# Attention's output stored as two halves by the attention stage, two squares on VectorE, the maxima's rows on ScalarE's queue

**Profiler page.** The page is one execution under the profiler, slowest core; times in us unless marked ns, Lnnn a source line. Parts: engine busy times, 40 slices in busy tenths (PEclk is TensorE's granted clock), DMA queues, the critical chain, the costliest instruction groups (busy, mean ns, idle before and its releaser), DMA issues. The chain is left out here.

```text
span 2044.8 us, 30296 instructions
## 1 busy us (share of the span) xinstructions
PE 1835.7 (90%) x9562; PEld 1186.4 (58%) x9562; DVE 1224.4 (60%) x2616; ACT 910.4 (45%) x1774; POOL 797.1 (39%) x716
## 2 busy tenths in 40 slices
PE   7999998799999999999999779888888889798886
PEld 6787877444444444444444357666666667576765
DVE  6556674767777777776777164546364545455563
ACT  2232332155555555555555444434353434444454
POOL 3100000222333232233333246656565555565665
PEclk9899999599999999999999889998999989998998
DMA  7464555634444444444442230100102020202000
GB/s 272 169 224 162 216 197 208 133 89 109 98 112 104 98 98 98 100 108 92 91 91 60 76 87 11 44 25 7 63 1 67 1 70 1 68 1 63 5 22 21
DMA packets 133916, 182.07 MB, mean 89 GB/s; under 512 B 12386, under 2 KB 62562, under 8 KB 133230
## 3 DMA queue, kind: packets, MB, share of 16 engines
q1 hardware_dynamic: 133742, 179.96, 31.5%
HBM read 109.13 MB, written 70.27 MB: 88 GB/s over the span
## 5 line engine op out<-in xcount | busy, mean ns | idle before, releaser
L1111 ACT ACTIVATE probsT<-ps_st 128x512 f32<-128x512 f32 (+3 forms) x768 | 349.4, 488 | 332.8 <-PE ps_st L991 327.0
L1517 PE MATMUL bank<-h_part,guT 128*128 128x512 f32 x1408 | 400.5, 407 | 25.8 <-ACT acc L1605 11.1
L1729 DVE SCALAR_TENSOR_TENSOR acc<-bank,gsc,acc 128x512 f32<-128x512 f32 x352 | 263.7, 749 | 261.7 <-ACT acc L1605 183.0
L1001 PE MATMUL ps_s<-kstack,qstack 96*128 96x512 f32 (+1 forms) x768 | 310.1, 437 | 26.6 <-DMA kstack<-k_hi 13.3
L1517 PEld LDWEIGHTS bank<-h_part,guT 128*128 128x128 f32 x1408 | 268.6, 194 | 108.7 <-ACT acc L1605 18.4
L1526 PE MATMUL ps_y<-dnT,act_part 128*128 128x512 f32 x1056 | 311.2, 408 | 20.8 <-POOL act_part L1440 10.6
L1134 DVE CUSTOM_DVE_ANT_0 ps_s<-ps_s,lower 128x384 f32<-128x384 f32 (+3 forms) x512 | 245.1, 510 | 134.9 <-PE ps_s L1001 129.6
L1447 POOL TENSOR_TENSOR acc<-acc,second 128x512 f32<-128x512 f32 x176 | 231.3, 1320 | 209.2 <-DVE acc L1729 208.0
L1001 PEld LDWEIGHTS ps_s<-kstack,qstack 96*128 96x128 f32 x768 | 142.9, 197 | 279.7 <-DVE mx L1134 110.2
L991 PE MATMUL ps_st<-qstack,kstack 98*128 98x512 f32 (+2 forms) x768 | 261.7, 361 | 0.0
L951 POOL TENSOR_SCALAR_AFFINE_SELECT probsT<-probsT 128x512 f32<-128x512 f32 x128 | 81.2, 634 | 433.9 <-ACT probsT L1111 433.9
(11 more groups left out here) (133 smaller groups left out, 1987.6 us busy)
## 6 DMA issues: line engine op xcount, KB each, us to landing
qstack<-q_hi SPq DMA_DIRECT2D x64, 256.0 KB, 4.3
kstack<-k_hi SPq DMA_DIRECT2D x64, 256.0 KB, 5.9
xh<-in_L_attn_x_dram SPq DMA_DIRECT2D x32, 256.0 KB, 4.1
q_hi<-qk_out SPq DMA_DIRECT2D x32, 256.0 KB, 2.1
q_lo<-qk_out SPq DMA_DIRECT2D x32, 256.0 KB, 2.5
k_hi<-qk_out SPq DMA_DIRECT2D x32, 256.0 KB, 2.0
k_lo<-qk_out SPq DMA_DIRECT2D x32, 256.0 KB, 2.3
v_rows<-v_out SPq DMA_DIRECT2D x32, 256.0 KB, 2.0
```

Of the source, the lines that this page charges most:

```text
L1001: ins = pe.matmul(ps_s[u % 2][:, a * width:(a + 1) * width], qstack[m % 2][0:STACK_K, h, i * P:(i + 1) * P], kstack[m % 2][0:STACK_K, h, f ...
L1111: act.activation(probsT[blk % RING][:, h, at:HALF], ps_st[u % RING][:, at:HALF], ACT.Exp).then_inc(exp_done, 1)
L1517: ins = pe.matmul(span.bank(unit)[:], guT[:, g, o:o + P], h_part[y][:, g, :], start=(y == 0), stop=(y == 1))
L1729: dve.scalar_tensor_tensor(out=a, in0=span.bank(unit)[:], scalar=gsc[:, o:o + 1], in1=a, op0=ALU.mult, op1=ALU.add).then_inc(dve_freed, 1)
```

**Old kernel.**

| | before |
|---|---|
| time, median of 3 runs | 2044.01 us (2041.38 to 2049.66) |
| profiled execution, its own time | 2046.56 us |
| its span | 2044.8 us |
| TensorE (PE) busy | 1835.7 us, 90% |
| VectorE (DVE) busy | 1224.4 us, 60% |
| ScalarE (ACT) busy | 910.4 us, 45% |
| GpSimd (POOL) busy | 797.1 us, 39% |
| ScalarE's exponentials of attention: busy, idle before | 349.4 us, 332.8 us |
| mean granted TensorE clock | 0.955 of full speed |

**Computes.**

```python
h = layernorm(x) * (1 + ca) + sa                     # x: 4 x 1024 x 512, mod: ca, sa, ga, cb, sb, gb per batch
q, k, v = h @ Wq, h @ Wk, h @ Wv                     # 16 heads of 32
s = einsum("bthd,bshd->bhts", q, k) * tril(ones(T, T))
attn = softmax(s / T ** 0.5)                         # masked places keep a score of 0
x = x + ga * (einsum("bhts,bshd->bthd", attn, v) @ Wo)
h = layernorm(x) * (1 + cb) + sb
gate, up = split(einsum("bsh,oh->bso", h, w_gate_up))    # fp4 weights with scales per group of 128, I = 1408
y = einsum("bsi,hi->bsh", silu(gate) * up, w_down)
out = x + gb * y / sqrt(mean(y * y) + 1e-6)
```

**Modification.** Attention makes both halves of its output (the high one by a ScalarE copy, the low one by a GpSimd subtraction) and stores two arrays; the feed-forward stage loads both straight into the matmuls' operands, the first two tiles a step ahead. The two maxima rows are sent by ScalarE's DMA queue rather than SyncE's. Residual rows and results are loaded and stored tile by tile. The output projections and the normalisation move one window earlier, the transposes go in the order 0, 2, 1, 3, and of four output squares two are taken from bn_stats on VectorE.

```diff
...
     dnT_dram = [nc.dram_tensor(f"dnT_{s}", (IC, P, D), F32).ap() for s in ("hi", "lo")]
-    attnT_dram = nc.dram_tensor("attnT", (NG, P, NTOK), F32).ap()
+    attnT_dram = [nc.dram_tensor(f"attnT_{s}", (NG, P, NTOK), F32).ap() for s in ("hi", "lo")]
...
-            MISC = {0: ("max", 1), 1: ("weight", 1), 5: ("max", 0), 6: ("weight", 0), 7: ("behind", 1), 9: ("behind", 0)}
+            MISC = {0: ("max", 1), 1: ("weight", 1), 5: ("max", 0), 8: ("weight", 0), 9: ("behind", 1), 10: ("behind", 0)}
...
-                def max_rows(m, half):
-                    for z in range(NPART):
-                        sp.dma_start(qstack[m % 2][MAX_ROW + z:MAX_ROW + z + 1, :, half * HALF:(half + 1) * HALF].bitcast(F32),
-                                     cT[z * GH:(z + 1) * GH, :].bitcast(F32)).then_inc(max_loaded[half], DMA)
                 def store(n, half):
                     b, g = n // NG, n % NG
                     sp.wait_ge(attn_done, 2 * n + half + 1)
-                    sp.dma_start(attnT_dram[g, :, b * T + half * HALF:b * T + (half + 1) * HALF], attn[:, half, :]).then_inc(attn_stored[half], DMA)
+                    for s, part in enumerate((total, rest)):
+                        sp.dma_start(attnT_dram[s][g, :, b * T + half * HALF:b * T + (half + 1) * HALF], part[half][:]).then_inc(attn_stored[half], DMA)
...
                 def add_masked(n, half):
                     pool.wait_ge(misc_read, misc_no(n, ("weight", 1)) + 1 if half else misc_no(n - 1, ("behind", 0)) + 1)
-                    wait(pool, attn_done, 2 * (n - 1) + half + 1)
+                    wait(pool, attn_stored[half], n * 2 * DMA)
...
                 def finish(n, half):
                     pool.wait_ge(inv_done, 2 * n + half + 1)
-                    pool.tensor_tensor(attn[:, half, :], attn[:, half, :], total[half][:], ALU.mult).then_inc(attn_done, 1)
+                    pool.tensor_tensor(attn[:, half, :], attn[:, half, :], total[half][:], ALU.mult).then_inc(attn_scaled, 1)
+                def low_attention(n, half):
+                    pool.wait_ge(attn_high, 2 * n + half + 1)
+                    pool.tensor_tensor(rest[half][:].bitcast(F32R), attn[:, half, :], total[half][:], ALU.subtract).then_inc(attn_done, 1)
...
                         if n >= 1 and blk == 2:
                             finish(n - 1, 1)
-                        if n >= 0 and blk == SHORT:
-                            add_masked(n, 1)
+                        if n >= 1 and blk == SHORT:
+                            low_attention(n - 1, 1)
                         if n >= 0 and blk == 6:
                             finish(n, 0)
-                        if n < STEPS - 1 and blk == 10:
+                            add_masked(n, 1)
+                        if n >= 0 and blk == 8:
+                            low_attention(n, 0)
+                        if n < STEPS - 1 and blk == 11:
                             add_masked(n + 1, 0)
                 finish(STEPS - 1, 1)
+                low_attention(STEPS - 1, 1)
...
                     if what == "max":
                         wait(act, max_loaded[1 - half], (n + 1) * NPART * DMA)
-                        ins = act.activation(cT[:], ps_misc[0:NPART * GH, :], ACT.Copy)
+                        act.activation(cT[:], ps_misc[0:NPART * GH, :], ACT.Copy).then_inc(misc_read, 1)
+                        act.wait_ge(misc_read, misc_no(n, key) + 1)
+                        m = n if half else n + 1
+                        for z in range(NPART):
+                            act.dma_start(qstack[m % 2][MAX_ROW + z:MAX_ROW + z + 1, :, half * HALF:(half + 1) * HALF].bitcast(F32),
+                                          cT[z * GH:(z + 1) * GH, :].bitcast(F32)).then_inc(max_loaded[half], DMA)
+                        return
                     elif what == "weight":
...
+                def high_attention(n, half):
+                    act.wait_ge(attn_scaled, 2 * n + half + 1)
+                    act.activation(total[half][:].bitcast(F32R), attn[:, half, :], ACT.Copy).then_inc(attn_high, 1)
...
+                        if n >= 1 and blk == 3:
+                            high_attention(n - 1, 1)
+                        if n >= 0 and blk == 7:
+                            high_attention(n, 0)
+                high_attention(STEPS - 1, 1)
...
-            WO_AT = 4
-            XHAT_AT = 9
+            WO_AT = 3
+            XHAT_AT = 8
+            TURNS = (0, 2, 1, 3)
...
                 def load_attn(n, a):
                     if a >= 2 or not isinstance(n, int) or n:
-                        sp.wait_ge(attn_lo, NT * n + a - 1)
+                        sp.wait_ge(x1_done, NT * n + a - 1)
                     fence(sp)
-                    sp.dma_start(attn_raw[a % 2][:], attnT_dram.rearrange("g p t -> p g t")[:, :, bass.ds((n * NT + a) * P, P)]).then_inc(attn_loaded[a % 2], DMA)
-                def load_x(n, i):
+                    for s in range(2):
+                        sp.dma_start(attn_part[s][a % 2][:].bitcast(F32), attnT_dram[s].rearrange("g p t -> p g t")[:, :, bass.ds((n * NT + a) * P, P)]).then_inc(attn_loaded[a % 2], DMA)
+                def load_x(n, i, a):
                     if not isinstance(n, int) or n:
-                        sp.wait_ge(o_stored, upto(o_stored, (n - 1) * DMA))
+                        sp.wait_ge(o_stored[a], upto(o_stored[a], (n - 1) * DMA))
                     fence(sp)
-                    sp.dma_start(x1[i][:], x_tok[bass.ds(n * TOK, TOK), :].rearrange("(a p) d -> p a d", p=P)).then_inc(x_loaded, DMA)
-                def store(t, i):
-                    sp.wait_ge(o_done, NT * t + NT)
+                    sp.dma_start(x1[i][:, a, :], x_tok[bass.ds((n * NT + a) * P, P), :]).then_inc(x_loaded[a], DMA)
+                def store(t, i, a):
+                    sp.wait_ge(o_done, NT * t + a + 1)
                     fence(sp)
-                    sp.dma_start(out_tok[bass.ds(t * TOK, TOK), :].rearrange("(a p) d -> p a d", p=P), x1[i][:]).then_inc(o_stored, DMA)
+                    sp.dma_start(out_tok[bass.ds((t * NT + a) * P, P), :], x1[i][:, a, :]).then_inc(o_stored[a], DMA)
                 def opening():
-                    load_attn(0, 0)
-                    load_attn(0, 1)
-                    load_x(0, 0)
+                    for a in range(2):
+                        load_attn(0, a)
+                        load_x(0, 0, a)
                     load_gate(GA, 0, ga_loaded)
-                    load_attn(0, 2)
-                    load_attn(0, 3)
+                    for a in range(2, NT):
+                        load_x(0, 0, a)
                     for at in range(NIB):
                         load_weight_rows(sp, dnT[1], dnT_dram[1], at, dn_in[1])
+                    for a in range(2, NT):
+                        load_attn(0, a)
+                    for a in range(2):
+                        load_attn(1, a)
...
-                    load_x(t + 1, 1 - i)
                     for a in range(NT):
+                        load_x(t + 1, 1 - i, a)
+                    for a in range(2, NT):
                         load_attn(t + 1, a)
-                    store(t, i)
+                    if not isinstance(t, int) or t + 2 < FSTEPS:
+                        for a in range(2):
+                            load_attn(t + 2, a)
+                    for a in range(NT):
+                        store(t, i, a)
...
-                def split(n, a):
-                    pool.wait_ge(attn_hi, NT * n + a + 1)
-                    fence(pool)
-                    pool.tensor_tensor(attn_part[1][a % 2][:], attn_raw[a % 2][:], attn_part[0][a % 2][:].bitcast(F32), ALU.subtract).then_inc(attn_lo, 1)
...
-                    pool.wait_ge(ss_done, NT * t + NT)
+                    pool.wait_ge(ss_done, 2 * t + 2)
                     fence(pool)
-                    pool.tensor_scalar(ms[:], ss[:], 1.0 / D, RMS_EPS, ALU.mult, ALU.add).then_inc(ms_self, 1)
-                    pool.wait_ge(ms_self, t + 1)
+                    pool.tensor_scalar(ms[:, 0:2], ss[:, 0:2], 1.0 / D, RMS_EPS, ALU.mult, ALU.add).then_inc(ms_self, 1)
+                    pool.wait_ge(meansq_done, 2 * t + 2)
+                    fence(pool)
+                    pool.tensor_scalar(ms[:, 2:4], ss[:, 2:4], 1.0, RMS_EPS, ALU.mult, ALU.add).then_inc(ms_self, 1)
...
-                    pe.wait_ge(attn_lo, NT * n + a + 1)
+                    pe.wait_ge(attn_loaded[a % 2], (2 * n + a // 2 + 1) * 2 * DMA)
...
-                    for k in range(KC):
+                    for k in TURNS:
...
-                def attention_high(span, n, a):
-                    act.wait_ge(attn_loaded[a % 2], (2 * n + a // 2 + 1) * DMA)
-                    if a >= 2:
-                        act.wait_ge(filled, span.full(("wo", a - 2)))
-                    fence(act)
-                    act.activation(attn_part[0][a % 2][:], attn_raw[a % 2][:], ACT.Copy).then_inc(attn_hi, 1)
...
                 def square(t, a):
```

(120 more changed lines are left out.)

**Effect.** The edit saved 2.5% of the run time.

The changed kernel takes 1993.35 us (median of four runs, 1991.35 to 1995.9) against 2045.93 us before (2041.38 to 2049.66): 52.6 us less, a ratio of 0.9745 with a 95% interval of 0.9726 to 0.9764. The profiled execution took 1992.96 us, its span 1991.2 us.

What follows compares the result with a forecast made beforehand. TensorE was taken to bound the kernel, at 90% of the span; 84 us off its path less 21 us of new costs gave a net 63 us and 1981 us, between 1952 and 2010 us.

Steps and rivals of the forecast that it cites:

- 84 us off the path: Feed-forward steps: 53.4 us of split waits, 16 for normalised rows, 10 of clock, 5 for transposes and squares.
- 21 us of new costs: Attention stalls 4 us, longer tail into the stores 3, waits in the feed-forward opening 8, waits for bank evictions 6.
- all of the 53.4 us: Before the output projections: TensorE's 53.4 us of waits for GpSimd's low half should go with both halves loaded ready-made.
- their 16 us: Before the transposes: normalised rows one window earlier save some 16 us, 24.7 less the opening's 8.1 us.
- clock term: First projection of seven feed-forward steps: without its wait it runs at higher clock, 7 x 1.4 = 10 us.
- 6 back in waits for evictions: Feed-forward steps: some of the freed time turns into waits for bank evictions, 6 us.
- my other 5 us: Feed-forward steps: new order of the transposes and squares shared with VectorE may give 5 us more.
- 11 us for it and the tail of attention: Feed-forward opening: TensorE's waits grow by 8 us behind weight loads and first residual; longer tail into the stores, 3 us.
- 4 us forecast: Attention: ScalarE's copies and GpSimd's subtractions fall on engines that idle a great deal, so only 4 us of stalls.
- The way to the other side: Attention: ScalarE's copy waits for GpSimd's scaling, stalling TensorE 2.5 us at 32 halves, 80 us, making 2061 us; slower 0.03.

**Why the prediction was right, and where it was not.**

The forecast was 1981 us, within 1952 to 2010 us, by 84 us off the path less 21 us of new costs; the kernel took 1993.35 us. The range and the direction held; two of the new costs were sized too small, by 18 us together, and the gain in the steps too, by 9 us. That these errors go against each other was luck.

- **The main cause: TensorE no longer waits for the split of attention's output.** Before, GpSimd made a tile's low half behind a whole window of other work, and TensorE stood 53.4 us in seven steps before the projections. With both halves loaded ready-made these waits are gone. With ScalarE's copy and GpSimd's subtraction put back in the feed-forward stage (fed by one of the two stored arrays, all else left changed), TensorE waited 36.9 us in the steps again and the kernel took 2035.7 us, 42 us more than with the change (1993.35 us) and only 10 us less than before. I had put all of the 53.4 us down to GpSimd's low half; some of it was the load of the tile. In four of the seven steps before, ScalarE's copy for the first projection stood 4.62 to 5.20 us for that load, and TensorE 4.74 to 5.81 us behind it. With the split put back, but the first two tiles loaded a step ahead and the projections a window earlier, no first projection waited longer than 2.00 us.
- **The normalised rows one window earlier were worth their 16 us.** I took 16 us for them. With the normalising alone put back into the last two windows, TensorE waited 21.4 us for it in seven steps and the kernel took 2012.32 us, 19 us more than with the change.
- **The sum of the feed-forward steps came out 9 us above the forecast, and its clock term was too small.** I took 84 us off and gave 6 back in waits for evictions, 78 us; the trace shows 86.9 us less from the first gate product to the end. Of these, 65.4 us are idle time of TensorE: its waits for the split and the rows gave 70.0 us, and its other idle time grew by 4.6 us, with the waits for VectorE's evictions up from 5.1 to 13.2 us. The other 21.4 us are busy time, 718.3 us before and 696.9 us after for the same matmuls. For the clock I had taken 10 us: a first projection that waits 5.7 us and then runs 4.40 us in each of the seven steps. The trace of before has it in four (waits of 5.70, 5.57, 5.81 and 4.74 us; 4.40, 4.41, 5.48 and 4.43 us for the matmuls, against 3.01 us), which is 6.7 us; behind the 5.70 us wait the granted clock was 0.66 of full speed over those 4.40 us, a mean of its two levels. The rest of the shorter busy time lies elsewhere in the steps. With the split put back it was 699.5 us in this stretch, with the normalising put back 702.8 us, so neither of them alone explains it; for the order of the transposes and the shared squares, my other 5 us, there is no run.
- **The opening was mis-sized: 11 us for it and the tail of attention, 19.0 us measured.** The step of the argument was right, that two tiles now stand behind eight weight loads in the queue, but its price was not: with these tiles put ahead of the weights the second wait of the opening fell from 16.56 to 3.46 us and the kernel from 1993.35 to 1980.06 us, so this order alone cost 13 us.
- **Attention was mis-sized, and by a mechanism that I had not named: 4 us forecast, 14.3 us measured.** I looked at ScalarE's slack and took its copies for nearly free. They were: with each copy made twice the kernel took 1984.9 us, less than with one. Issuing the maxima's rows there cost the step nothing either (48.71 us with the rows back on SyncE's queue, 48.70 us on ScalarE's). What cost 0.5 us a step is GpSimd's subtraction of the low half: it starts 0.09 us ahead of a small VectorE operation, which then takes 1.22 us instead of 0.17 us, and TensorE waits 0.45 us for the maximum behind it. With the copy moved to GpSimd, or made twice, the subtraction starts later, TensorE's waits for these maxima fall from 8.1 us in the kernel to 1.8 and 1.9 us, and the step is 0.46 us shorter. The other 0.3 us a step came with the new order of the small products or the doubled stores; which of the two stays open.
- **The way to the other side did not come about.** ScalarE, held by a copy that waits for GpSimd, was to stall the exponentials by 2.5 us at each half of a step. TensorE's waits for exponentials ahead of its score matmuls were 4.2 us in the whole kernel.

The Trainium skill, "SBUF — State Buffer", section "SBUF: two separate sides", says that a VectorE instruction with two inputs in SBUF contends with a GpSimd instruction that reads SBUF, and that whichever starts first holds the shared ports for the whole instruction. With GpSimd's subtraction the trace agrees: the small operation has two such inputs and ends within 0.03 us of it, at 712.28 against 712.25 us. In the kernel with ScalarE's copy moved to GpSimd it differs: there the small operation started at 656.73 us, behind a GpSimd copy of 656.64 to 658.13 us, and ended at 657.28 us, before the copy did; so it was not held for the whole of that instruction.

**What to carry to other kernels.**

A conversion that sits between a load and the matmul can be moved to where the data is made, if the engines there are idle: TensorE then waits for a load that can be sent ahead, not for a place in another engine's list. Here that was worth 42 us. When loads are reordered to fetch ahead, read the queue from its head: two tiles that were needed now cost 13 us by standing behind 2.8 MB of weights. And a slack engine is not the only price of new work: place it so that its two-input operations don't start just before a short VectorE operation on which TensorE's next input hangs.

**What the runs showed of the hardware that I had not expected.**

- A VectorE operation on 16 columns took 0.17, 0.55 or 1.22 us at its median, by what GpSimd had begun: nothing, a one-input copy of 1.49 us, or a two-input subtraction of 1.28 us.
- More work on ScalarE made the kernel faster: with each copy doubled 1984.9 us, with one 1993.35 us, mostly because it moved a GpSimd operation by 0.4 us: the step became 0.46 us shorter, 7.4 us over the 16 steps.
- Two transfers issued by ScalarE held it for 1.3 us, with no cost to an attention step in the middle of the stage: TensorE's score matmul came 0.36 us late behind them and caught up within 4 us, at a place where it had waited for VectorE before.
